# An mLSTM block with a routed attention layer: VectorE's gates ahead of its scans, filler products in TensorE's prologue

### What does this kernel compute?

```python
# x: (16, 256, 128); attention part: gated recurrence over the 256 tokens
pre = jnp.einsum('btd,df->btf', layernorm(x), W) + b
i_pre, f_pre, o_pre, z = jnp.split(pre, 4, axis=-1)
def step(carry, inp):
    m_next = jnp.maximum(f_t + m, i_t)
    i_s = jnp.exp(i_t - m_next); f_s = jnp.exp(f_t + m - m_next)
    c = f_s * c + i_s * tz_t
    n = f_s * n + i_s
    h = o_t * (c / (n + EPS_N))
x = x + out / rms * scale                     # out: all h of a sequence
# routed part, on layernorm(x)
h = relu(layernorm(x @ rW1.T + rb1) * ln_g + ln_b)
probs = softmax(h @ rW2.T + rb2)              # 8 experts
tp, ti = jax.lax.top_k(probs, 2); tp = tp / tp.sum(-1, keepdims=True)
gates = (one_hot(ti, NE) * tp[..., None]).sum(-2)
# each expert: 16-head attention of head size 8 over all 256 tokens
o = softmax(q @ k.T * scale) @ v
out = out + (o @ ow.T + ob) * gate            # summed over the 8 experts
x = x + out
```

### What was edited?

In the cycles: VectorE does the gates of q2 in cycle 4 ahead of the scans of q1 and of the factors; ScalarE does the exponential that the gates need after the first of the second four score exponentials instead of after the last; ScalarE copies the hidden state from PSUM to SBUF first and squares it from there. In the prologue: TensorE multiplies the identity by itself (into a bank that nobody reads yet) at six places, (12, 2, 8, 18, 4, 2) times; q and k of the first pair are projected ahead of the router's last transpose and the logits; and GpSimd copies x_cur ahead of the router norm's root.

```diff
+BUSY = (12, 2, 8, 18, 4, 2)
@@ GpSimd, prologue
-            rsqrt(rs3, mv3, ve3, "mv3_ready", "ve3_ready", "rs3_ready", 0)
             pool.wait_ge(s["xhT_ready"], 1)
             tokens_in(0)
+            rsqrt(rs3, mv3, ve3, "mv3_ready", "ve3_ready", "rs3_ready", 0)
@@ ScalarE, hidden_tokens
-                for j in range(2):
-                    src = from_halves()[:, :, j, :] if bank is None else tile2(bank[:, j * 128:(j + 1) * 128])
-                    act.activation(tile2(sq[:, j * 128:(j + 1) * 128]), src, ACT.Square,
-                                   accum_out=ssq[:, j:j + 1]).then_inc(s["ssq_ready"], 1)
                 dst = row_halves(h_tok) if bank is None else h_tok[:, :]
                 src = from_halves() if bank is None else bank[:, 0:T]
                 act.activation(dst, src, ACT.Copy).then_inc(s["htok_ready"], 1)
+                act.wait_ge(s["htok_ready"], q + 1)
+                for j in range(2):
+                    act.activation(sq[:, j * 128:(j + 1) * 128], h_tok[:, j * 128:(j + 1) * 128], ACT.Square,
+                                   accum_out=ssq[:, j:j + 1]).then_inc(s["ssq_ready"], 1)
@@ ScalarE, cycle
+                if q2 is not None and p == 4:
+                    gate_exp(q2)
                 for c in range(1, 4):
                     exp(n, p, 1, c)
...
-                if q2 is not None and p == 4:
-                    gate_exp(q2)
@@ VectorE, cycle
                 if q1 is not None and p == 4:
                     forget_chunk(q1, 3)
+                if q2 is not None and p == 4:
+                    gates(q2)
+                if q1 is not None and p == 4:
                     scans(q1)
                     stabilized(q1)
                     denominators(q1)
...
                     factors(n - 1, (p - 1) % PAIRS, b if p >= 1 else b - 1)
                 if q0 is not None and p == 2:
                     moments_in(q0)
-                if q2 is not None and p == 4:
-                    gates(q2)
@@ TensorE, prologue
-            pe.wait_ge(s["w_first"], 16 * 3)
...
+            def busy(count):
+                for _ in range(count):
+                    pe.matmul(ps_t[0][:, 0:128], ident[:, :], ident[:, :], start=True, stop=True)
+
+            busy(BUSY[0])
+            pe.wait_ge(s["w_first"], 16 * 3)
             normed_t(0, ps_v)
+            busy(BUSY[1])
             forget_input(0)
             output_z(0, ps_s[0])
             normed_t(1, ps_v)
             pe.wait_ge(s["th_ready"], 1)
             forget_input(1)
             output_z(1, ps_s[0][:, 512:1024])
+            busy(BUSY[2])
             hidden_t(0, ps_s[1])
+            busy(BUSY[3])
             pe.wait_ge(s["w_small"], 16 * NSMALL)
             routed_t(0, ps_v)
             router_hidden(0, ps_v)
+            pe.wait_ge(s["w_in"], 16 * 5)
+            pe.wait_ge(s["xcur_ready"], 1)
+            pe.wait_ge(s["oz_ready"], 1)
+            qk_proj(0, ps_s[0])
+            busy(BUSY[4])
             pe.wait_ge(s["hr_ready"], 1)
             router_hidden_t(0, ps_v)
             pe.wait_ge(s["th_ready"], 2)
             logits(0)
-            pe.wait_ge(s["w_in"], 16 * 5)
-            pe.wait_ge(s["xcur_ready"], 1)
-            pe.wait_ge(s["oz_ready"], 1)
-            qk_proj(0, ps_s[0])
             v_proj(0, ps_t[1])
             pe.wait_ge(s["lg_ready"], 1)
             choices_t(0, ps_v)
+            busy(BUSY[5])
```

### What does the profiler show before the change?

The page is one execution under the profiler, slowest core; times in us unless marked ns, Lnnn a source line. Parts: engine busy times, 40 slices in busy tenths (PEclk is TensorE's granted clock), DMA queues, the critical chain, the costliest instruction groups (busy, mean ns, idle before and its releaser), DMA issues.

```text
span 1080.5 us, 33543 instructions
## 1 busy us (share of the span) xinstructions
PE 966.6 (89%) x12222; PEld 724.4 (67%) x12222; DVE 893.9 (83%) x2195; ACT 825.2 (76%) x2646; POOL 697.5 (65%) x850
## 2 busy tenths in 40 slices
PE   3678989899898998989899898998989899899997
PEld 2456766677666776767677676776766677677775
DVE  6688888989888888888989888888888988887762
ACT  2377969689696977969689696977969689697974
POOL 2156757667575775757668575775757667576765
PEclk8598999999899998989999898999989999999999
DMA  6000000000000000000000000000000000000000
GB/s 193 1 2 2 2 7 0 5 0 0 5 0 5 0 0 5 0 5 0 5 0 0 5 0 5 0 0 5 0 5 0 5 1 2 7 2 7 2 6 7
DMA packets 9503, 7.94 MB, mean 7 GB/s; under 512 B 1896, under 2 KB 8176, under 8 KB 9456
## 3 DMA queue, kind: packets, MB, share of 16 engines
q1 hardware_dynamic: 9024, 7.04, 2.1%
q10 hardware_dynamic: 432, 0.26, 0.1%
HBM read 5.20 MB, written 2.10 MB: 7 GB/s over the span
## 4 chain that ended last, share of the span: by engine, by line
PE 63%; DVE 18%; ACT 12%; issue 5%; POOL 1%; DMA 0%; DVEq 0%; POOLq 0%; ACTq 0%
PE ps_mv L872 20%; PE ps_s L995 17%; PE ps_mv L1025 15%; PE ps_t L1011 10%; ACT prob L414 6%; ACT probT L422 3%; DVE negmax L694 3%; DVE g_e L660 3%; DVE rdn L563 1%; DVE q_m L676 1%; DVE run_m L547 1%; DVE o_m L713 1%; DVE goh L647 1%; DVE gate L657 1%; DVE run_n L548 1%
## 5 line engine op out<-in xcount | busy, mean ns | idle before, releaser
L260 POOL TENSOR_TENSOR prob<-prob,fac 128x512 f32<-128x512 f32 x512 | 518.8, 1044 | 286.7 <-DVE fac L707 286.6
L414 ACT ACTIVATE prob<-ps_s,negmax 128x256 f32<-128x256 f32 x1024 | 479.0, 489 | 129.4 <-DVE negmax L694 129.4
L694 DVE TENSOR_REDUCE negmax<-ps_s 128x2 f32<-128x512 f32 x512 | 330.5, 683 | 39.2 <-PE ps_s L995 37.8
L995 PE MATMUL ps_s<-k_m,q_m 64*128 64x256 f32 x2048 | 282.0, 402 | 65.5 <-DVE xs L717 51.3
L422 ACT ACTIVATE probT<-ps_t 128x1024 f32<-128x1024 f32 x256 | 266.8, 1042 | 66.8 <-PE ps_t L1011 65.5
L995 PEld LDWEIGHTS ps_s<-k_m,q_m 64*128 64x128 f32 x2048 | 182.6, 191 | 119.6 <-issue 82.4
L1025 PE MATMUL ps_mv<-probT,v_m 128*64 128x256 f32 x2048 | 245.4, 382 | 0.2 <-DVE o_m L713 0.2
L414 ACT ACTIVATION_READ_ACCUMULATOR prob<-ps_s,negmax 128x1 f32 x1024 | 227.2, 222 | 0.0
L1025 PEld LDWEIGHTS ps_mv<-probT,v_m 128*64 128x64 f32 x2048 | 150.0, 139 | 76.7 <-issue 7.1
L1011 PEld LDWEIGHTS ps_t<-ident,prob 64*128 64x128 f32 x4096 | 159.8, 141 | 49.3 <-issue 44.3
L1011 PE MATMUL ps_t<-ident,prob 64*128 64x64 f32 x4096 | 182.2, 228 | 1.9 <-ACT probT L422 1.9
(11 more groups left out here) (126 smaller groups left out, 829.2 us busy)
## 6 DMA issues: line engine op xcount, KB each, us to landing
out<-xs SPq DMA_DIRECT2D x16, 128.0 KB, 1.8
xs<-in_x SPq DMA_DIRECT2D x1, 640.0 KB, 9.5
q_w<-in_qW SPq DMA_DIRECT2D x1, 512.0 KB, 4.9
k_w<-in_kW SPq DMA_DIRECT2D x1, 512.0 KB, 5.8
v_w<-in_vW SPq DMA_DIRECT2D x1, 512.0 KB, 6.5
v_b<-in_vb SPq DMA_DIRECT2D x1, 512.0 KB, 7.4
o_w<-in_oW SPq DMA_DIRECT2D x1, 512.0 KB, 7.9
w_gates<-in_W ACTq DMA_DIRECT2D x1, 256.0 KB, 3.3
```

Of the source, the lines that this page charges most:

```text
L260: pool.tensor_tensor(pr, pr, bc(fac[:, u * 4 + 2 * h:u * 4 + 2 * h + 2], T), ALU.mult).then_inc(s["scaled_ready"], 1)
L414: act.activation(prob[u][:, c * T:(c + 1) * T], ps_s[r][:, c * T:(c + 1) * T], ACT.Exp, bias=negmax[:, u * 4 + c:u * 4 + c + 1], accum_out ...
L694: dve.tensor_reduce(negmax[:, u * 4 + 2 * h:u * 4 + 2 * h + 2], ps_s[r][:, h * 512:(h + 1) * 512].rearrange("p (c k) -> p c k", c=2), AX.X ...
L995: last = pe.matmul(ps_s[r][:, h * 512 + j * T:h * 512 + (j + 1) * T], q_m[p % 2][64 * h:64 * h + 64, r * T + j * 128:r * T + (j + 1) * 128 ...
```

### How fast was the old version?

| what | value |
|---|---|
| time, median of 3 (lowest, highest) | 1081.76 us (1080.79, 1082.24) |
| the profiled execution: its time; span of its trace | 1082.55 us; 1080.5 us |
| TensorE matmul busy | 966.6 us (89%) |
| VectorE busy | 893.9 us (83%) |
| ScalarE busy | 825.2 us (76%) |
| GpSimd busy | 697.5 us (65%) |
| granted TensorE clock, mean over the span | 0.95 |
| chain that ended last, by engine | PE 63%, DVE 18%, ACT 12%, issue 5% |
| line 660 (g_e) in that chain | 3% of the span |
| 16 score matmuls in the chain, at 39.52 us; at 378.32 us | 3.79 us; 2.03 us |

### What happened to the run time?

Change in run time: -0.83%.

The changed kernel takes 1073.49 us (median of 4 runs, 1070.91 to 1074.51) against 1082.0 us of the kernel before in the same runs: a ratio of 0.9917, 95% interval 0.9900 to 0.9933. It is faster by 8.5 us. The forecast was 20 us. The two profiled executions lie further apart than the medians, 1082.55 and 1070.91 us, so that what is read from the traces adds up to about 11.8 us and not to 8.5.

The account below looks back on a forecast made before the run. The prediction took VectorE to bound the kernel once per sequence, at pair 4, with its gates ahead of the factors. Gains of 11 (loop), 5 (half clock) and 4 us (prologue) summed to 20: about 1062 us, range 1043 to 1074.

Parts of the forecast that it names:

- Gates ahead of the factors shrink because GpSimd is idle then: Cycle 4, VectorE: the gate block shrinks from about 4.2 to about 1.3 us, so xs comes almost 3 us earlier.
- The gain is capped by g_cur, at 0.8 us per sequence: Later factors delay GpSimd's scalings and g_cur, which g_T waits for; TensorE's projections gain some 0.8 us, 11 us in all.
- The other bound: In the loop, if g_cur doesn't hold the gain back: 3 us times 13 give 1040 us; no chance of its own.
- A shorter stand should spare part of the half-clock stretch: 5 us: Behind TensorE's 4.00 us wait for xs in the loop: a shorter wait spares part of the half-clock time, 5 us.
- Prologue, 4 us: Before the loop: filler products hold TensorE's clock through transposes, first scores and second projections; at most 6 us, 4 counted.
- 14 equal sequences: Whole loop: the gain of some 0.8 us at TensorE's projections was taken over 14 sequences, giving 11 us.
- The hidden state's copy ahead of its squares: In the cycles: it frees TensorE earlier, but ScalarE bounds that stretch, so it gains nothing.

### Why was the prediction right on the new wait and wrong on the clock?

The main cause of the measured outcome: the change takes 3 us of VectorE work out of the way of TensorE in every sequence, but makes a new wait of 2.3 us two steps later, for GpSimd's g_cur copy, and the half clock around that wait costs no less than before. With the clock held in both kernels the change was worth 0.69 us per sequence, the time from one cycle 4 to the next; in the two kernels as they are 0.51 us were left (64.80 to 64.29 us), and 8.5 us in all. With the wait for g_cur alone taken away from the changed kernel it took 1019.1 us; with the wait left and TensorE only kept busy in it, 1047.6 us.

- Gates ahead of the factors shrink because GpSimd is idle then: right. The two g_e products fell from 1.97 to 0.38 us, and the previous sequence's output comes 3 us earlier: TensorE's stand ahead of the last scores went from 4.00 to 1.13 us. All 32 g_e products had a median of 965 ns before, close to one GpSimd scaling (1.04 us), and 176 ns after. By the Trainium skill (SBUF — State Buffer, "Who interferes with whom"), a VectorE operation with two SBUF inputs contends with a GpSimd operation that reads SBUF, through a shared port pair that is an exclusive lock; the traces agree: just ahead of these products, within the same scalings, a reciprocal with one input took 0.17 us, as it does after the change.
- The gain is capped by g_cur, at 0.8 us per sequence: right. TensorE's projections begin 0.87 us earlier within the sequence (1.5 in those where the half clock before fell on the work ahead of them), and with the clock held at 1.00 in both kernels the change is worth 0.69 us (63.05 against 62.36 us). The other bound, 3 us per sequence and 1040 us if g_cur doesn't hold the gain back, had the wait about right and left out the clock: with a place per sequence for g_T, the tile that g_cur is copied from, the period is 60.38 us, 2.67 us below the kernel before with its clock held, but the half clock goes too, and the time was 1019.1 us. On the kernel before, the same places changed nothing (ratio 1.0002), so this wait came with the change.
- "A shorter stand should spare part of the half-clock stretch: 5 us": this is the step that failed, in sign. Within a sequence TensorE's idle time there fell only from 4.00 and 0.30 us to 1.13 and 2.29 us, with about 1.3 us of work between, and the longer part now comes last. The projections behind it ran at half clock before as well (1.12 us for v's, 0.66 at full clock). But in the late sequences the half clock now lasts through the values too, 3.18 us instead of 1.9 to 2.2 (1.93 at full clock), and at most 0.3 us of the lead are left one cycle later. The price per sequence rose from 1.75 us to 1.93 us on average, and to some 2.5 us in the late sequences (64.9 against 62.36 us). Over twelve sequences the 0.69 us are 8.3 us; the clock took 2 us of it in the profiled run, where the prediction had added 5. Three of the four timed runs were slower than that profiled one, at a lower mean clock (0.956 to 0.960 against 0.961).
- Prologue, 4 us: too much. Alone it brought 1.9 us, with an interval that includes no gain (ratio 0.9978 to 1.0003). It chooses the first experts about 2 us earlier in every trace (31.55 to 31.82 us against 33.67 to 34.09), but the fillers, identity products in TensorE's waits, didn't hold the clock through the first scores. The trace of the changed kernel shows where it fell, though no run took it apart: with q and k projected early TensorE stands 2.09 us ahead of the transpose of the choices, the granted clock is 0.50 from 35 to 40 us, and the first scores take 3.78 us, where 3.79 us had been and about 2 us expected. The two identity products behind the choices' transpose then run at half clock and take 1.22 us, with the masks' products behind them.
- The sum counted 14 equal sequences. In the last step between two cycles 4, where a first norm is no longer due, the traces differ by 2.6 us (62.54 against 59.97 us). The change had no stand there ahead of the last scores and kept its clock, which the kernel before lost; with that clock held the kernel before takes 60.90 us, so 1.6 of the 2.6 us are the half clock's. Here, once, the spared half clock that the prediction hoped for came. The windows over projections and values, before and then after (busy us of PE, PEld, DVE, ACT and POOL, granted clock, DMA share, GB/s):

```profile
929.00:932.00 3.00, 3.00 (x18) 2.17 (x16) 1.92 (x5) 2.28 (x8) 0.00 (x0) 0.50 0.02 3
...
918.00:921.00 3.00, 2.88 (x32) 2.36 (x32) 2.15 (x6) 3.00 (x12) 0.11 (x1) 1.00 0.03 5
```

- The hidden state's copy ahead of its squares had been put at nothing; it was not tried alone, and the traces bear the nothing out. With the clock held by products in the stand, before and after, TensorE's wait for that copy falls from 0.67 to 0.15 us, but the way from the projections behind it to the next ones takes 7.22 us instead of 6.52, with two short waits for ScalarE's probT in it:

```profile
549.29 0.66 PE L874 MATMUL ps_mv<-v_w,x_cur 128*64 128x128 f32 x8 [0.67 <-ACT h_tok L375]
...
541.34 0.66 PE L875 MATMUL ps_mv<-v_w,x_cur 128*64 128x128 f32 x8 [0.15 <-ACT h_tok L372]
```

### What carries over to other kernels?

When work moves forward on one engine, follow what moves back: the factors came 1.3 us later, with GpSimd's scalings behind them, and a copy at their end that nobody had waited for became the next stop. Look up who overwrites what, for a place of its own per sequence for that tile was worth 54 us here, stand and half clock together, and nothing before the change. Price TensorE's stands with what follows them: count the stretch at half clock as part of the stand's cost, ask what work it falls on after the change, and try fillers there, which alone gave 26 us after the change and about 20 us before it. Don't credit a change with a lead in one trace: traces of the same code stood up to 2.7 us apart at the first cycle 4.

### What did the runs show of the hardware that was not expected?

The half clock can take back a small gain almost whole. With the gates moved alone the period was 64.75 us against 64.80, though TensorE began its projections 0.9 to 1.5 us earlier in each sequence. In the changed kernel the period went from 62.4 us (twice, with projections and values at full clock) to 64.9 us within six sequences of the same code, with the clock (third number from the end) at 0.98 over the first five and 0.95 over the next six:

```profile
136.59:453.57 316.98, 295.53 (x3812) 220.72 (x3810) 267.46 (x686) 258.34 (x826) 218.33 (x261) 0.98 0.01 2
453.57:843.06 389.49, 363.55 (x4574) 269.43 (x4572) 321.09 (x823) 310.62 (x991) 262.87 (x313) 0.95 0.01 2
```

Where in a sequence the half-clock stretch falls decides its price; what sets that place stays open here.

Added instructions can cost more than their own time: 14 or 8 products in the loop of the kernel before, either way with two doubled waits, went with 131 and 130 packets on the instruction queue instead of 31, and TensorE stood up to 3.1 us once in most passes of the loop, about where one pass ends and the next begins. That stand is not the whole price: with the clock held in the projections the period was 67.0 us with the 14 products, 4.0 us more than with 4 wide ones. With 8 products at another place of the changed kernel and no added wait it was 32 packets, with the 4 wide products and no added wait 31. By the Trainium skill (Runtime: NRT & Kernel Launch, "Instruction fetch mechanics"), a taken branch to code outside the loaded window fetches it anew before execution goes on; the packets and the stand agree with that. Whether the loop's length or its place in the program decided was not tried.
